# Adapter blocks fetched by SyncE, and branch products moved into the front phase of an attention and feed-forward kernel

## What was changed

The B blocks of a slot are no longer fetched row by row by GpSimd and turned by TensorE through PSUM, with a copy by ScalarE and one by VectorE for each half. The host lays B out with the channel on the partition, and SyncE fetches 16 blocks of 64 KB for each slot, straight into `bt`, at addresses from registers; 16 ids are loaded into registers by one call. In `bt` the channel chunk is now the innermost index, so the weights of an input product are read with a step of 8 elements. The branch products go two by two into the front phase's slots, after attend, and SyncE stores eight adapters at once. The rows of `tab_t2` and of its operand `ubuf` take another order, `c_stage` gets memory of its own, and the front phase's loops of TensorE, ScalarE and SyncE are written out.

```diff
+            def adapters(n0, n, u, body):
+                at = ids[0:1, bass.ds((body * 2 + u) * 16 + n0, n)]
+                return nc.values_load_multi_w_load_instructions(
+                    at, engines=[mybir.EngineType.SP], min_val=0, max_val=NA2 - 1,
+                    skip_runtime_bounds_check_because="adapter ids index the adapter tables")[1]
+
+            def load_b(u, body, first=False):
+                i = adapters(0, 16, u, body)
+                if not first:
+                    sp.wait_ge(xb_mm[u], 2 * body)
+                for w, tab in enumerate((io["bx"][0:NA2], io["bx"][NA1:NA1 + NA2])):
+                    for q in range(8):
+                        sp.dma_start(bt[:, u, w, q * R:(q + 1) * R, :].rearrange("p r c -> p (r c)"),
+                                     tab[bass.ds(i[8 * w + q], 1)].rearrange("i p c -> (i p) c")
+                                     ).then_inc(b_in[u], 16)
...
+            for u in range(2):
+                load_b(u, 0, first=True)
             sp.wait_ge(tc_mm, 16)
...
+            for u in range(2):
+                load_x0(u, 0)
             load_a(1)
...
-            with sp.Fori(2, NBODY) as body:
+            def store_w(g):
+                sp.wait_ge(tw_ev, 4 * g + 4)
+                sp.dma_start(aw[8 * g:8 * g + 8], ws[g % 2].rearrange("p j c -> p (j c)")
+                             ).then_inc(tw_out[g % 2], 16)
+
+            for body in range(2, NBODY):
+                store_w(body - 2)
                 load_a(body)
...
@@ TensorE
-            pe.wait_ge(tl_ev2, 4)
-            for g in range(8):
-                for j in range(H):
...
-            def turn_b(u, body, first=False):
...
+            def branch(g, j):
...
                     pe.wait_ge(s_min[1 - u], 2 * body + 2 * u)
+                    pe.wait_ge(tw_ev, 4 * body + 2 * u)
...
             def slot(f, b, first=False):
                 if f:
-                    turn_b(*f, first)
                     xb(f[0], 0, f[1], first)
                 if b:
                     attend(*b)
+                    for j in (2 * b[0], 2 * b[0] + 1):
+                        branch(b[1], j)
                 if f:
                     xb(f[0], 1, f[1])
...
@@ ScalarE: copy_b goes from each slot, and
                 k(5, 8)
                 if b:
+                    for j in (2 * b[0], 2 * b[0] + 1):
+                        branch(b[1], j)
                     keep_o(*b)
...
-            act.wait_ge(tc_out, 16)
-            for k in range(4):
-                act.wait_ge(tw_out[k], 16 * 8)
             slot((0, 0), None, first=True)
```

More of the change, by code:

```diff
@@ L82, in program @@
         select = con[:, C_SEL:C_SEL + 4 * R]
-        ids = sb("ids", [1, B], I32)
+        ids = sb("ids", [1, 2 * B], I32)
         rowno = sb("rowno", [P, NGRP], I32)
@@ L103, in program @@
         b2_tab = xt[:, :, :, :].rearrange("p u j c -> p (u j c)")
-        brow = sb("brow", [P, 2, 2, D])
-        bt = sb("bt", [P, 2, 2, NCH, P])
+        c_stage = sb("c_stage", [P, 4 * D])
+        bt = sb("bt", [P, 2, 2, 8 * R, NCH])
         cbuf = sb("cbuf", [P, 8192])
@@ L112, in program @@
         prob = sb("prob", [P, 2, 4, H * T])
-        c_stage = bt[:, :, :, :, :].rearrange("p u w k c -> p (u w k c)")
         obd = sb("obd", [P, 2, H * P])
@@ L159, in program @@
         ws = [av[:, u, :].rearrange("p (j c) -> p j c", j=H) for u in range(2)]
-        ws += [soft[:, u, :, :].rearrange("p j c -> p (j c)").rearrange("p (j c) -> p j c", j=H)
-               for u in range(2)]
         eps_c = sb("eps_c", [P, 1])
@@ L176, in program @@
         tw_mm = sem("tw_mm"); tw_ev = sem("tw_ev")
-        tw_out = sem("tw_out", 4)
+        tw_out = sem("tw_out", 2)
         tab_out = sem("tab_out"); tg_out = sem("tg_out"); gate_ok = sem("gate_ok")
@@ L182, in program @@
         x_in = sem("x_in", 4); b_in = sem("b_in", 2); rows_in = sem("rows_in", 2)
-        wt_mm = sem("wt_mm", 2); wt_ok = sem("wt_ok", 2); cp_ok = sem("cp_ok", 2)
+        cp_ok = sem("cp_ok", 2)
         xb_mm = sem("xb_mm", 2); bn_ok = sem("bn_ok", 2);
@@ L210, in _ @@
         def _(sp):
-            sp.dma_start(ids[:, :], io["ids2"].unsqueeze(0)).then_inc(in_ids, 16)
+            sp.dma_start(ids[:, :], io["ids"].unsqueeze(0)).then_inc(in_ids, 16)
             sp.dma_start(bvt[:, :, :], io["bv"].rearrange("k h c -> h k c")).then_inc(in_bv, 16)
@@ L236, in _ @@
             sp.wait_ge(tc_ev, 16)
-            sp.dma_start(tab_c.rearrange("(p i) c -> p (i c)", p=P), c_stage).then_inc(tc_out, 16)
+            sp.dma_start(tab_c.rearrange("(p i) c -> p (i c)", p=P), c_stage[:, :]).then_inc(tc_out, 16)
             sp.wait_ge(tl_ev2, 4)
@@ L248, in _ @@
                                  [:, s]).then_inc(tg_out, 16)
-            sp.wait_ge(tc_mm, 16)
[L252 to L259, removed]
@@ L261, in _ @@
-            load_a(0, first=True)
+            sp.wait_ge(in_ids, 16)
+            def adapters(n0, n, u, body):
[12 more added lines that the diff above has]
+                                     ).then_inc(b_in[u], 16)
@@ new lines, in load_x0, with load_a @@
+            def load_x0(u, body, first=False):
+                for k in range(2):
+                    sp.dma_start(xt[:, u, 2 * k:2 * k + 2, :],
+                                 io["x"][bass.ds(((body * 2 + u) * 2 + k) * 2, 2)]
+                                 .rearrange("n p c -> p n c")).then_inc(x_in[2 * u + k], 16)
+            def load_a(body):
+                for u in range(2):
+                    load_b(u, body)
+                    load_x0(u, body)
+            for u in range(2):
+                load_b(u, 0, first=True)
@@ L262, in _ @@
+            sp.wait_ge(tc_mm, 16)
+            for u in range(2):
+                load_x0(u, 0)
             load_a(1)
             sp.dma_start(tab_t2[:, 0:H * R, :], io["a2t"]).then_inc(t2_copy, 16)
-            with sp.Fori(2, NBODY) as body:
+            aw = tab_t2.rearrange("i (w r j) c -> w i r (j c)", w=2, j=H)[1]
+            def store_w(g):
+                sp.wait_ge(tw_ev, 4 * g + 4)
+                sp.dma_start(aw[8 * g:8 * g + 8], ws[g % 2].rearrange("p j c -> p (j c)")
+                             ).then_inc(tw_out[g % 2], 16)
@@ L266, in _ @@
+            for body in range(2, NBODY):
+                store_w(body - 2)
                 load_a(body)
[L267 to L271, removed]
+            for g in range(NBODY - 2, NBODY):
+                store_w(g)
             def load_t2(u, i2):
@@ L297, in _ @@
                 sp.wait_ge(xb_mm[u], 2 * NBODY)
-                for k in range(2):
-                    sp.wait_ge(tw_out[2 * u + k], 16 * 8)
+                sp.wait_ge(tw_out[u], 16 * 4)
             sp.wait_ge(t2_copy, 16)
@@ L302, in _ @@
             for u in range(2):
-                load_t2(u, adapters(u, 0))
+                load_t2(u, adapters(8, 8, u, 0))
                 load_x(u, 0, first=True)
@@ L306, in _ @@
                 for u in range(2):
-                    i2 = adapters(u, body + 1)
+                    i2 = adapters(8, 8, u, body + 1)
                     store_c(u, body)
@@ L381, in _ @@
             mm.then_inc(tl_t, 1)
-            pe.wait_ge(tl_ev2, 4)
-            for g in range(8):
-                for j in range(H):
[L386 to L394, removed]
-            def turn_b(u, body, first=False):
[L399 to L408, removed]
+            def branch(g, j):
+                n = 4 * g + j
+                if n >= 4:
+                    pe.wait_ge(tw_ev, n - 3)
+                for k in range(2):
+                    c = 2 * j + k
+                    mm = pe.matmul(ps[:, 4 + j, 0:HD],
+                                   a2_tab[:, c * D + g * P:c * D + (g + 1) * P],
+                                   wbr[:, k * HD:(k + 1) * HD], start=(k == 0), stop=(k == 1))
+                mm.then_inc(tw_mm, 1)
             def xb(u, w, body, first=False):
                 if w == 0:
+                    pe.wait_ge(b_in[u], 256 * (body + 1))
                     for k in range(2):
@@ L416, in xb @@
                         pe.wait_ge(ms_ok[u], body)
-                for k in range(2):
-                    pe.wait_ge(wt_ok[k], 4 * body + 2 * u + w + 1)
                 for c in range(NCH):
@@ L421, in xb @@
                         mm = pe.matmul(ps[32 * j:32 * j + 32, 2 + u, w * P:(w + 1) * P],
-                                       bt[:, u, w, c, 32 * j:32 * j + 32],
+                                       bt[:, u, w, 32 * j:32 * j + 32, c],
                                        xt[:, u, j, c * P:(c + 1) * P],
@@ L504, in _ @@
             pe.wait_ge(tl_ev, 5)
-            pe.wait_ge(tw_ev, 32)
+            pe.wait_ge(tl_ev2, 4)
             slot((0, 0), None, first=True)
             body_a(0, first=True)
-            with pe.Fori(1, NBODY - 1) as body:
+            for body in range(1, NBODY - 1):
                 body_a(body)
@@ L589, in _ @@
                 i0 = 32 * half + 16 * s
```

(40 more changed lines are left out.)

## The computation

```python
Bx   = einsum('bni,bri->bnr', x, B1[id1]);  c1 = einsum('bnr,bor->bno', Bx, A1[id1])
x    = x + attention(c1)             # 4 heads of 256, causal sigmoid scores
Bx2  = einsum('bni,bri->bnr', x, B2[id2]);  c2 = einsum('bnr,bor->bno', Bx2, A2[id2])
H_res, H_pre, H_post = ...           # from rms-normed c2; H_res by 50 Sinkhorn rounds on 4x4
y    = einsum('btnc,btn->btc', c2_streams, H_pre) @ W_branch
x    = x + H_res @ c2_streams + y * H_post
```

## The kernel as it stood

| what | before |
|---|---|
| median of 3 runs | 826.96 us |
| profiled execution: its time, its span | 835.04 us, 833.2 us |
| TensorE busy (matmul) | 559.2 us, 67% |
| VectorE busy | 510.9 us, 61% |
| ScalarE busy | 321.8 us, 39% |
| GpSimd busy | 245.5 us, 29% |
| moved by DMA | 165.83 MB, mean 199 GB/s |
| VectorE copies of turned B (L938) | 32, mean 687 ns |

### Profiler output for the unedited kernel

How to read it: one execution, slowest core, us unless ns; L and a number is a source line. 1 busy time by engine, 2 the same in 40 slices (tenths; PEclk the granted TensorE clock), 3 DMA queues, 4 the chain that set the end, 5 groups by cost and what they waited for, 6 DMA issues and landing times. The chain is left out here.

```text
span 833.2 us, 16113 instructions
## 1 busy us (share of the span) xinstructions
PE 559.2 (67%) x5516; PEld 391.1 (47%) x5516; DVE 510.9 (61%) x1250; ACT 321.8 (39%) x1168; POOL 245.5 (29%) x276
## 2 busy tenths in 40 slices
PE   3867777767646565375523858656576569898786
PEld 3656665656535454364512434333333335555453
DVE  6000035454588889888889699998888962232232
ACT  0312235353456655655553344444444411111110
POOL 0103065657433134121004322232121323334330
PEclk9869999999965666666655896796566879899898
DMA  8937469867641244040080075556163679979784
GB/s 243 365 110 273 140 209 375 309 245 233 233 155 54 102 155 156 4 152 1 2 293 35 26 249 201 215 221 227 61 217 130 224 258 336 318 276 366 288 321 184
DMA packets 64180, 165.83 MB, mean 199 GB/s; under 512 B 8885, under 2 KB 30146, under 8 KB 63810
## 3 DMA queue, kind: packets, MB, share of 16 engines
q1 hardware_dynamic: 51330, 134.46, 44.6%
q0 software_dynamic: 8448, 26.55, 10.0%
q10 hardware_dynamic: 4352, 4.20, 1.5%
HBM read 124.62 MB, written 44.76 MB: 203 GB/s over the span
## 5 line engine op out<-in xcount | busy, mean ns | idle before, releaser
L542 PE MATMUL ps<-cbuf 128*64 128x256 f32 x1024 | 165.0, 471 | 93.1 <-DVE xt L1223 43.9
L542 PEld LDWEIGHTS ps<-cbuf 128*64 128x64 f32 x1024 | 83.5, 165 | 159.4 <-issue 85.5
L1223 DVE TENSOR_TENSOR xt<-xt,ps 128x512 f32<-128x512 f32 x128 | 83.9, 680 | 112.1 <-PE ps L550 112.0
L1379 POOL TENSOR_TENSOR ubuf<-d_all,u_all 128x512 f32<-128x512 f32 (+1 forms) x64 | 70.6, 1125 | 249.1 <-PE ps L521 229.8
L1011 DVE TENSOR_REDUCE small<-st 128x64 f32<-128x256 f32 x388 | 142.8, 408 | 0.0
L1004 DVE TENSOR_TENSOR st<-kc,uv 128x256 f32<-128x256 f32 x196 | 87.5, 487 | 17.7 <-ACT uv L682 16.9
L1004 DVE TENSOR_TENSOR st<-kr,uv 128x256 f32<-128x256 f32 x192 | 83.0, 473 | 18.8 <-ACT uv L682 18.5
L677 ACT ACTIVATE lcol<-small 128x64 f32<-128x64 f32 x196 | 49.9, 256 | 103.5 <-DVE small L1011 96.6
L677 ACT ACTIVATE lrow<-small 128x64 f32<-128x64 f32 x200 | 51.0, 256 | 94.8 <-DVE small L1011 85.6
L806 ACT ACTIVATE cbuf<-ps 128x512 f32<-128x512 f32 x64 | 36.0, 587 | 131.4 <-PE ps L521 131.4
L421 PE MATMUL ps<-xt,bt 128*32 128x128 f32 x2048 | 86.0, 336 | 0.1
(11 more groups left out here) (138 smaller groups left out, 745.1 us busy)
## 6 DMA issues: line engine op xcount, KB each, us to landing
xt<-in_x SPq DMA_DIRECT2D x32, 1024.0 KB, 8.6
xt<-in_xrow SPq DMA_DIRECT2D x32, 1024.0 KB, 7.9
out<-xt SPq DMA_DIRECT2D x32, 1024.0 KB, 4.9
cbuf<-tab_t SPq DMA_DIRECT2D x128, 128.0 KB, 3.3
cbuf<-in_a2c SPq DMA_DIRECT2D x1, 4096.0 KB, 15.0
tab_c<-bt SPq DMA_DIRECT2D x1, 2048.0 KB, 7.2
tab_t<-av ACTq DMA_DIRECT2D x16, 128.0 KB
tab_t<-soft ACTq DMA_DIRECT2D x16, 128.0 KB
```

The lines of the kernel that those rows point to most:

```text
L542: pe.matmul(ps[64 * q:64 * q + 64, 4 + j, h * HD:(h + 1) * HD], ut[:, u, j, n * P + 64 * q:n * P + 64 * q + 64], t2[:, u, 2 * j + q, :], s ...
L1223: dve.tensor_tensor(v, v, ps[:, 4 + j, :], ALU.add).then_inc(f_ok[j], 1)
L1379: pool.tensor_tensor(ubuf[:, b, :].rearrange("p (k r) -> p k r", r=R), bc(d_all[:, pair, :].rearrange("p g k -> p (g k)"), 2, [P, 32, R]), ...
```

## Timing with the edit

The kernel now needs 2.1% more time.

The changed kernel takes 845.31 us (median of 4 runs, 840.84 to 849.88), the kernel before 827.83 us beside it: ratio 1.0208 (95% interval 1.0163 to 1.0253). It is slower, where 816 us was forecast. The profiled execution of after took 849.88 us (span 848.0 us), that of before 835.04 us (span 833.2 us); these lie 4.6 and 7.2 us above their medians, so stages are compared by traces and whole kernels by medians and ratios.

What follows compares the result with a forecast made beforehand. Setup held by branch products and ScalarE's store waits, early slots by a chain of small steps, later ones by VectorE's Sinkhorn steps; 827 - 15 (setup) + 8 (early) - 4 (Sinkhorn) = 816 us, 8 in 10 between 795 and 842.

Steps and rivals of the forecast that it cites:

- The start: Setup, first input product: x issued near 83 us behind 32 block fetches, landing at 89, about 15 us less.
- The early slots: Front phase, first eight slots, 13.5 us each on a chain of small steps: +1 us a slot, +8 us.
- the price of the products: Early slots, between attend and second input product: two branch products add 1.9 us, from four at 3.72 us in the setup.
- some waiting for x: Early slots: x is issued last in SyncE's queue, so some waiting was added, within +1 us a slot.
- The removed copies: Early slots: removing two ScalarE copies of 0.60 us takes 1.2 us out of the chain.
- SyncE's load of a slot: Early slots: SyncE busy about 8 + 1 + 1.5 us a slot, under the slot's 13.5 us.
- the prediction's strongest counter-case: Early slots: fetch and x issue exceed a slot, 4 us more in each of eight, no Sinkhorn gain: 850 us; slower 0.21.
- The Sinkhorn slots: Front phase, later eight slots: VectorE loses 1.4 us of copies, waiting gives most back; -0.5 us a slot, -4 us.
- The back phase: After the front phase: left alone, its rows and weights only change order; no term in the sum.

## Review

### Why the prediction was wrong

**The main cause.** Fetching the B blocks through SyncE's queue costs more than it saves, and it eats the gain of the other half of the change. With the old fetch by GpSimd put back alone, the kernel took 811.83 us, 0.9817 of the kernel before; with the branch products put back into the setup alone and SyncE's fetch kept, it took 840.04 us, 1.0155 of it; both together, the change as made, 845.31 us, 1.0208. So the move of the branch products is worth some 14 us by itself, the fetch costs some 15 us by itself, and on top of the moved products it costs 33.5 us.

The profiled executions of the kernel with the old fetch and of the kernel as changed differ by 39.3 us. Of these, 20.0 us lie at the start: the first attend (the first TensorE step of a slot's second half) came at 85.94 us with the old fetch and at 105.90 with SyncE's, because the 32 fetches of the first two slots (18.10 us to issue) stand between the setup's table stores and the first x loads, which leave at 82.72 instead of 62.65 us. Issuing these fetches earlier, while SyncE waited for tables, and changing nothing else gave back 15.8 us and brought the kernel to 829.46 us, level with before; in its trace the first attend came 12.5 us earlier. Another 8.4 us lie in the early slots, as the points below show, and the Sinkhorn slots give 3.1 back. The last 14.1 us lie in the back phase, which runs the same instructions in both; they are not explained, so that some 25 of the 39.3 us are traced to the fetch and to what it removed.

**The sum by stages.** Forecast were -15 us at the start, +8 in the early slots, -4 in the Sinkhorn slots and nothing behind them, -11 in all, to 816 us. The profiled executions show -13.3, +21.9, +2.0 and +4.1, which is +14.8. Of the 25.8 us between the two sums, 13.9 lie in the early slots and 6.0 in the Sinkhorn slots.

**The start: right.** The prediction had x issued near 83 us and landed at 89, some 15 us less than before. x was issued at 82.72, the first input product started at 90.59, and the first attend moved by 13.3 us. Inside that sum the fetch takes back 20 us: with the old fetch and the moved products the first attend comes 33 us earlier than before. The same fetch costs 3.5 us there when the products stay in the setup (first attend at 122.73 us against 119.19).

**The early slots: the step that failed.** The prediction took two branch products at 1.9 us, the price of the setup at full clock, removed copies at 1.2 us, and some waiting for x: +1 us a slot, +8 us for eight. The seven slots between the first and the eighth attend took 21.9 us more. The term that failed is the price of the products: it was carried over from a stretch with another clock. In a regular slot they cost 3.64 us at a granted clock of 0.60, that is 1.2 GHz for most of the stretch where 1.00, or 2.4 GHz, was granted before. The turning of B that the change removes had kept TensorE's idling ahead of attend at 1.7 us; without it that is 3.7 us. With the old fetch and its turning of B back, the same products at the same place ran at 1.00 and took 1.99 us; with idle transposes added instead, slots in which the clock held took 2.00 us and one in which it fell (0.60) 3.61 us. From the start of attend to the end of the second input product the seven slots took 5.5 to 6.2 us, against 4.45 us in each slot with the old fetch: the clock is 10.9 us of the 21.9. The products at full clock are another 13.5 us, the missing copies take 6 us off, and the one slot that waited long for x adds some 3. The Trainium skill's page "TensorE: Matmul & The Clock Gate", Part 1, says that the throttled state is the default and activity releases it. These traces agree, with 0.60 behind 3.69 us of idling and 1.00 behind 1.73 us. What exactly must lie ahead for the clock to hold is left open: with the transposes added, 1.79 us of idling was followed by slow products in one slot and 2.61 us by fast ones in another.

The removed copies gave 0.85 us a slot, not 1.2. In one slot the input product also waited for x for 5.9 us, when SyncE's sixteen fetches took 16.93 us to issue beside the copy of A2 in device memory; that slot took 19.6 us.

**SyncE's load of a slot: size right, room too small.** The prediction had read eight fetches as 4 us and put sixteen with ids and x at 10.5 us, under a slot of 13.5. Sixteen fetches alone took 8.2 to 10.8 us in all slots but the one of 16.93. In most slots this stayed hidden behind the slow slots of 16.4 us; but with the branch products moved ahead of attend, where they cost the chain little, the kernel went only to 826.51 us, since the input product then waited 16.6 us for x in all and slots of 12.6 us alternated with slots of 16 to 17. With two transfers a slot of the same bytes (always the same blocks, so with a different result) these waits went, but for 1.24 us, and the kernel took 807.60 us. So the prediction's strongest counter-case, issues that exceed a slot, came true in one slot and was near in the others, but did not set most of the time.

**The Sinkhorn slots: wrong sign, small.** Forecast -4 us, measured +2.0. The prediction had VectorE save 1.4 us of copies a slot and lose most of it to the later input product. VectorE's busy time fell by 7.8 us, but it waited 5.6 us more for the input product and 5.7 us more for ScalarE. The two kernels with one half each tell these apart. With SyncE's fetch alone (no copies, no products in the slots) the wait for the input product stayed at 1.0 us, that for ScalarE was 19.2 us against 13.3, and the stretch took 216.55 us against 216.79: leaving out the copies gained next to nothing. With the moved products alone the wait for the input product was 5.7 us, that for ScalarE 13.3, and the stretch took 221.96 us.

**The back phase: not explained.** It was taken as unchanged and took 4.1 us more in the profiled execution. From VectorE's first addition to the end, the same work, the profiled executions took 370.2 us before, 374.8 after, 360.4 with the old fetch put back and 366.3 with the early fetches. The kernel as changed and the one with the early fetches run the same instructions there, and their traces differ by 8.5 us, more than the 4.6 us between before and after; so nothing is put down to the change here. No run was made for it, and why the back phase differs between traces stays open. GpSimd's `ubuf` products, which take their factors in the new order, cost the same: 1125 ns each before, 1126 after.

### What to carry to other kernels

A transfer that is issued in small pieces is paid twice, once by the bytes and once by what stands behind it in the issuing engine's queue: before moving a fetch to another engine, list what that queue has to issue next and whether the critical path waits for it. The Trainium skill's page "DMA: Bandwidth & Descriptors", Rules for kernel authors, says that spreading transfers over issuing engines only saves issue time and gives no bandwidth. No run here spread them; but issue time was dear here, since taking away fourteen of sixteen issues a slot, with the same bytes moved, gave back 18.9 us. And when work is taken from TensorE just ahead of a chain, price the products that follow at the clock they will be granted, not at the one they had.

### What the runs showed of the hardware that was not expected

- Two branch products, four 128x256 products of f32, cost 1.99 us at a granted clock of 1.00 and 3.64 us at 0.60. With B turned ahead, TensorE idled 1.7 to 1.8 us in front of attend and they took 1.99 us in all eight early slots; without it, it idled 3.6 to 4.2 us in six of eight slots, and they took 2.93 to 3.67 us there. With eight transposes (1.09 us) added there, the products took 1.99 to 2.00 us in five slots and 2.89 to 3.61 us in three.
- The clock also fell without a long gap: with two transfers a slot it was granted at 0.51 between 100.5 and 106.6 us, where an input product took 3.65 us (1.99 at full clock), though no wait of TensorE in the 10 us before was longer than 1.19 us.
- Thirty-two fetches of 64 KB at register addresses took SyncE 18.10 us to issue with TensorE, VectorE and ScalarE idle, 23.33 us in the setup behind the store of a table of 2 MB, and 35.03 us beside the branch products and their stores.
- Weights read with a step of 8 elements load in 139 ns (median of 128x32) where packed ones took 110 ns; it was hidden, the 64 products of an input product taking 1.99 us against 1.96.
